# Four-layer graph network: whole-row gathers with kept features in the last layer, and another VectorE order in layer 2

**Profiler page.** How to read it: one execution, slowest core, us unless ns; L and a number is a source line. 1 busy time by engine, 2 the same in 40 slices (tenths; PEclk the granted TensorE clock), 3 DMA queues, 4 the chain that set the end, 5 groups by cost and what they waited for, 6 DMA issues and landing times. The chain is left out here.

```text
span 6466.6 us, 88906 instructions
## 1 busy us (share of the span) xinstructions
PE 3643.2 (56%) x24239; PEld 2656.4 (41%) x24240; DVE 3510.5 (54%) x5907; ACT 1660.1 (26%) x7012; POOL 2721.6 (42%) x2503
## 2 busy tenths in 40 slices
PE   1111112489775111137777686999997867765552
PEld 1111110356552111126565554666665645543332
DVE  3444428542341999977776433122222369995554
ACT  0000002011012111037776100000000359993442
POOL 3777760447540000036664045133221037767773
PEclk9999999999887555568888898999999988887776
DMA  6333320223213111136666133222221147773333
GB/s 219 59 59 59 60 25 3 83 77 109 83 52 139 31 30 26 30 108 191 192 193 149 61 111 113 72 68 84 68 67 58 40 138 229 233 201 93 100 99 105
DMA packets 441885, 632.71 MB, mean 98 GB/s; under 512 B 197178, under 2 KB 323963, under 8 KB 440760
## 3 DMA queue, kind: packets, MB, share of 16 engines
q0 software_dynamic: 176512, 306.93, 18.8%
q1 hardware_dynamic: 178312, 290.98, 14.0%
q10 hardware_dynamic: 86960, 33.59, 2.0%
HBM read 564.11 MB, written 66.96 MB: 98 GB/s over the span
## 5 line engine op out<-in xcount | busy, mean ns | idle before, releaser
L1092 POOL DMA_INDIRECT ge_g<-gat_src,ge_ix x444 | 420.6, 947 | 1219.3 <-PEq L1197 947.3
L373 POOL DMA_INDIRECT counts<-val,idx x392 | 650.0, 1658 | 232.9 <-issue 129.7
L558 PE MATMUL ps<-dc_c,dg_tab 128*128 128x384 f16 x2500 | 693.7, 330 | 50.2 <-DMA dg_tab<-tab 41.9
L559 PE MATMUL ps<-dc_c,dg_tab 128*128 128x256 f16 x2500 | 686.5, 275 | 0.0
L994 DVE CUSTOM_DVE_ANT_0 gm_junk<-gm_ab,gm_mask 128x3200 bf16<-128x3200 f32 x200 | 684.5, 3487 | 0.0
L1959 POOL DMA_INDIRECT as_c<-att_col,ae_ix x416 | 406.5, 977 | 474.0 <-POOLq L123 344.8
L1219 PE MATMUL ps<-ge_m,ge_s 128*128 128x260 f32 x1776 | 496.7, 446 | 185.4 <-ACT ge_m L1190 177.6
L1398 POOL DMA_INDIRECT list<-rec,addr x392 | 385.8, 984 | 423.0 <-POOLq L123 235.4
L352 PE MATMUL ps<-ones,same 128*128 128x1 bf16 x3136 | 124.6, 165 | 764.7 <-DVEq L323 764.7
L1219 PEld LDWEIGHTS ps<-ge_m,ge_s 128*128 128x128 f32 x1776 | 392.5, 225 | 267.7 <-DVE gat_sums L1141 185.0
L2014 ACT ACTIVATE as_j<-as_y 128x129 f32<-128x129 f32 x1664 | 492.4, 298 | 28.5 <-DVE as_y L1987 26.7
(11 more groups left out here) (315 smaller groups left out, 7176.3 us busy)
## 6 DMA issues: line engine op xcount, KB each, us to landing
gin_c<-counts SPq DMA_DIRECT2D x75, 800.0 KB
dc_c<-counts SPq DMA_DIRECT2D x75, 800.0 KB
rows<-src_row SPq DMA_DIRECT2D x49, 512.0 KB, 4.2
rows<-dst_row SPq DMA_DIRECT2D x49, 512.0 KB, 5.1
counts<-zeros SPq DMA_DIRECT2D x25, 800.0 KB, 14.9
gm_c<-counts ACTq DMA_DIRECT2D x25, 800.0 KB, 4.7
tab<-dc_hl POOLq DMA_DIRECT2D x15, 1280.0 KB
ge_lo<-lo SPq DMA_DIRECT2D x74, 192.0 KB
```

The lines of the kernel that those rows point to most:

```text
L373: pool.indirect_dma_start(out=T["counts"], out_offset=bass.IndirectOffsetOnAxis(ap=IX[:, h, k:k + 1], axis=0), in_=VA[:, h, k:k + 1], in_o ...
L558: pe.matmul(ps[:, 0:HALF], w, C[:, q, s % ST, 0:HALF], start=first, stop=end, skip_group_check=True)
L559: m = pe.matmul(ps[:, 512:512 + REST], w, C[:, q, s % ST, HALF:SW], start=first, stop=end, skip_group_check=True)
L1092: pool.indirect_dma_start(out=G[:, n % 2, k, :], out_offset=None, in_=T["gat_src"], in_offset=bass.IndirectOffsetOnAxis(ap=IX[:, c:c + 1], ...
```

**Timings so far.**

| | before |
|---|---|
| median of 3 runs | 6475.22 us (6462.07 to 6477.73) |
| profiled execution: its own time / span | 6468.63 us / 6466.6 us |
| PE, DVE, ACT, POOL busy, share of the span | 56%, 54%, 26%, 42% |
| DMA moved over the span | 632.71 MB, mean 98 GB/s |
| mean granted PE clock | 0.855 of full speed |
| second layer's edge stage, first gather's use to last message | 2841.9 to 3532.6 us |
| last layer's scores, first to last add (L1980) | 5270.6 to 5805.4 us |
| last layer's merge, first gather to last message | 5829.3 to 6385.3 us |

**Reference program.**

```python
def _gat_forward(x, edge_index, W, a, Wo, bo):        # second layer
    h = einsum('ni,hio->nho', x, W)
    e = s_src[src] + s_tgt[tgt];  e = where(e >= 0, e, 0.2 * e)
    ex = exp(e - segment_max(e, tgt)[tgt])
    alpha = ex / (segment_sum(ex, tgt)[tgt] + 1e-16)
    out = segment_sum(h[src] * alpha[:, :, None], tgt)   # [n, 512]
    return elu(out @ Wo + bo)

def head(...):                                        # fourth layer, for each of 4 heads
    feats = maximum(x @ w1 + bb1, 0) @ w2 + bb2          # [n, 64]
    x_cat = concatenate([feats[row], feats[col], elem[:, None]], axis=1)
    hid = maximum(x_cat @ a1 + aab1, 0)                  # [edges, 129]
    e1 = leaky_relu((hid @ a2 + aab2)[:, 0], 0.2)
    w = exp(e1 - max(e1))
    return segment_sum(w[:, None] * feats[col], row) / (segment_sum(w, row) + 1e-10)[:, None]
```

**Patch.** In the last layer `att_col` rows now hold the 516 units and the 256 features (3088 bytes), and a second table, `att_sc`, the units alone. In `att_scores` two chunks of every four gather whole rows; SyncE stores their features in slot order into `spill`, and the slot is filled again only after that store. The other two gather from `att_sc`. In `att_merge` two of four chunks are loaded from `spill` in one transfer and two are gathered from `att_ft`, with four buffers instead of two, and VectorE's work is cut into halves and interleaved. In the second layer VectorE reduces the three parts of the target's scores in one instruction, leaves out the minimum with 0 (padding slots gather a row of their own with scores of -1e30), waits for the six gathers on one semaphore, forms the messages in two instructions, and does the scores of the next group after the messages of this one. In `setup` the two lists are filled from tiles of their own, and the new row is stored.

```diff
@@ -53,6 +53,8 @@
 LN_EPS = 1e-5
 SLOTS = 416
 TN = 125
+KEPT = RING // 2
+FB = 4
 SN = ST * TN
 HALFN = 3 * TN
 RESTN = SN - HALFN
@@ -135,15 +137,17 @@
         "counts": dram("counts", [NP * NP + CRING * P, 1], F16),
         "tab0": dram("tab0", [NP, 2 * D], F16),
         "tab2": dram("tab2", [NP, 2 * F2], F16),
-        "gat_src": dram("gat_src", [NP, GW], F32),
+        "gat_src": dram("gat_src", [NP + 1, GW], F32),
         "list1": dram("list1", [P * SLOT1, 4], F32),
         "lo1": dram("lo1", [SLOT1, P], BF16),
         "gat_at": dram("gat_at", [HEADS, NP], F32),
         "list3": dram("list3", [P * SLOTS, 4], F32),
         "lo3": dram("lo3", [SLOTS, P], BF16),
         "ew3": dram("ew3", [SLOTS, PARTS, P], BF16),
-        "att_col": dram("att_col", [NODES, AW], F32),
+        "att_col": dram("att_col", [NODES, AW + PF], F32),
+        "att_sc": dram("att_sc", [NODES, AW], F32),
         "att_ft": dram("att_ft", [NODES, PF], F32),
+        "spill": dram("spill", [SLOTS // RING, P, KEPT, PF], F32),
         "att": dram("att", [NODES, PF], F32),
     }
     sb = lambda name, shape, dt=F32: nc.alloc_sbuf_tensor(name, shape, dt)
...
@@ -1061,7 +1071,7 @@
     s_self, s_taken, s_taken2, s_st, s_row, s_rused, s_e, s_x, s_s, s_md, s_ma, s_mg, s_acc = (n_(x) for x in (
         "self", "taken", "taken2", "turned", "rows", "rows_used", "scores", "exp", "same", "msg_v", "msg_s", "merged", "acc"))
     s_lo = [n_(f"lo{h}") for h in range(2)]
-    s_g = [[n_(f"in{h}{k}") for k in range(GC1)] for h in range(2)]
+    s_g = [n_(f"in{h}") for h in range(2)]
     RW = PARTS * 2 * HEADS
     lo = T["lo1"].rearrange("(g c) n -> g (c n)", c=GC1)
     with nc.sbuf_tensor("ge_g", [P, 2, GC1, GW], F32) as G, nc.sbuf_tensor("ge_m", [P, 2, GC1, 2, GB + HB], F32) as M, \
@@ -1087,10 +1097,10 @@
             for c in range(SLOT1):
                 n, k = c // GC1, c % GC1
                 if n >= 2:
-                    pool.wait_ge(s_md, c - 2 * GC1 + 1)
+                    pool.wait_ge(s_md, 2 * (n - 2) + k // 3 + 1)
                     pool.wait_ge(s_ma, HB * (c - 2 * GC1 + 1))
                 pool.indirect_dma_start(out=G[:, n % 2, k, :], out_offset=None, in_=T["gat_src"],
-                                        in_offset=bass.IndirectOffsetOnAxis(ap=IX[:, c:c + 1], axis=0)).then_inc(s_g[n % 2][k], 16)
+                                        in_offset=bass.IndirectOffsetOnAxis(ap=IX[:, c:c + 1], axis=0)).then_inc(s_g[n % 2], 16)
 
         def message(h, k, b):
             return (M[:, h, k, b, 0:GB], G[:, h, k, b * GB:(b + 1) * GB])
@@ -1111,18 +1121,14 @@
             def scores(n, h, turn):
                 dve.wait_ge(s_row, n + 3)
                 dve.sem_inc(s_taken, 1)
-                rows = PS[3][:, 512 * h:512 * h + GC1 * RW].rearrange("p (k j w) -> p k j w", k=GC1, j=PARTS)
-                ch(dve.tensor_copy(R[:, :, :], rows[:, :, 0, :]))
-                ch(dve.tensor_tensor(R[:, :, :], R[:, :, :], rows[:, :, 1, :], ALU.add))
-                ch(dve.tensor_tensor(R[:, :, :], R[:, :, :], rows[:, :, 2, :], ALU.add))
+                rows = PS[3][:, 512 * h:512 * h + GC1 * RW].rearrange("p (k j w) -> p k w j", k=GC1, j=PARTS)
+                ch(dve.tensor_reduce(R[:, :, :], rows, AX.X, ALU.add))
                 dve.sem_inc(s_rused, 1)
-                for k in range(GC1):
-                    dve.wait_ge(s_g[h][k], 16 * (turn + 1))
+                dve.wait_ge(s_g[h], 16 * GC1 * (turn + 1))
                 dve.sem_inc(s_taken, 1)
                 ch(dve.tensor_tensor(E[:, 0, :, :], G[:, h, :, GH:], R[:, :, 0:HEADS], ALU.add))
                 ch(dve.scalar_tensor_tensor(out=E[:, 1, :, :], in0=E[:, 0, :, :], scalar=0.2, in1=E[:, 0, :, :], op0=ALU.mult, op1=ALU.max))
-                ch(dve.tensor_tensor(E[:, 0, :, :], E[:, 1, :, :], R[:, :, HEADS:], ALU.subtract))
-                dve.tensor_scalar(X[:, h, :, :], E[:, 0, :, :], 0.0, None, ALU.min).then_inc(s_e, 1)
+                dve.tensor_tensor(X[:, h, :, :], E[:, 1, :, :], R[:, :, HEADS:], ALU.subtract).then_inc(s_e, 1)
 
             def same(n, h):
                 dve.tensor_tensor(S[:, h, :, :], K["iof"][:, :].unsqueeze(1).broadcast_to([P, GC1, P]),
@@ -1140,40 +1146,46 @@
                 o = OUT[:, bass.ds(tile, 1), :, :].rearrange("p a b w -> p (a b) w")
                 dve.tensor_tensor(o, o, PS[q][:, :].rearrange("p (b w) -> p b w", b=2)[:, :, 0:GB + HB], ALU.add).then_inc(s_acc, 1)
 
-            def messages(n, h, ks):
+            def messages(n, h):
                 dve.wait_ge(s_x, n + 1)
                 dve.sem_inc(s_taken, 1)
-                for k in ks:
-                    o, x = message(h, k, 0)
-                    dve.tensor_tensor(o.rearrange("p (h o) -> p h o", h=HB), x.rearrange("p (h o) -> p h o", h=HB),
-                                      M[:, h, k, 0, GB:].unsqueeze(2).broadcast_to([P, HB, HID]), ALU.mult).then_inc(s_md, 1)
-
-            def group(n, h, turn, after, ahead):
-                if ahead:
-                    onehot(n + 1, 1 - h, turn + h)
+                for k in (slice(0, 3), slice(3, GC1)):
+                    dve.tensor_tensor(M[:, h, k, 0, 0:GB].rearrange("p k (h o) -> p k h o", h=HB),
+                                      G[:, h, k, 0:GB].rearrange("p k (h o) -> p k h o", h=HB),
+                                      M[:, h, k, 0, GB:].unsqueeze(3).broadcast_to([P, 3, HB, HID]), ALU.mult).then_inc(s_md, 1)
+
+            def ahead(n, h, turn):
                 scores(n, h, turn)
-                if after:
-                    tiles = tiles_of(n - 1)
-                    add(n - 1, 0, tiles[0])
                 same(n, h)
-                if after:
-                    add(n - 1, 1, tiles[1])
-                messages(n, h, range(2))
-                if after:
-                    add(n - 1, 2, tiles[2])
-                messages(n, h, range(2, GC1))
 
             onehot(0, 0, 0)
-            group(0, 0, 0, False, True)
+            onehot(1, 1, 0)
+            ahead(0, 0, 0)
+            messages(0, 0)
+            onehot(2, 0, 1)
+            ahead(1, 1, 0)
             ch.reset()
-            with dve.Fori(0, NG1 // 2 - 1) as it:
-                group(2 * it + 1, 1, it, True, True)
-                group(2 * it + 2, 0, it + 1, True, True)
+
+            def group(n, h, turn):
+                messages(n, h)
+                tiles = tiles_of(n - 1)
+                for q in range(NQ1):
+                    add(n - 1, q, tiles[q])
+                if not (isinstance(n, int) and n == NG1 - 2):
+                    onehot(n + 2, h, turn + 1)
+                ahead(n + 1, 1 - h, turn + h)
+
+            with dve.Fori(0, NG1 // 2 - 2) as it:
+                group(2 * it + 1, 1, it)
+                group(2 * it + 2, 0, it + 1)
                 ch.reset()
-            group(NG1 - 1, 1, NG1 // 2 - 1, True, False)
-            tiles = tiles_of(NG1 - 1)
-            for q in range(NQ1):
-                add(NG1 - 1, q, tiles[q])
+            group(NG1 - 3, 1, NG1 // 2 - 2)
+            group(NG1 - 2, 0, NG1 // 2 - 1)
+            messages(NG1 - 1, 1)
+            for n in (NG1 - 2, NG1 - 1):
+                tiles = tiles_of(n)
+                for q in range(NQ1):
+                    add(n, q, tiles[q])
 
         @block.scalar
         def _(act):
@@ -1211,7 +1223,7 @@
                 pe.wait_ge(s_s, n + 1)
                 for k in range(GC1):
                     q = k // 2
-                    pe.wait_ge(s_md, GC1 * n + k + 1)
+                    pe.wait_ge(s_md, 2 * n + k // 3 + 1)
                     pe.wait_ge(s_ma, HB * (GC1 * n + k + 1))
                     if k % 2 == 0:
                         pe.wait_ge(s_acc, NQ1 * n + q + 1)
@@ -1717,11 +1729,12 @@
                 sp.dma_start(RT[TN:, j, :, :], VP[:, j, :].unsqueeze(1).broadcast_to([PARTS, TILES, AW])).then_inc(s_vo, 16)
             for t in range(TILES):
                 sp.wait_ge(s_cb, t + 1)
-                sp.dma_start(T["att_col"][t * TN:(t + 1) * TN, :], CB[0:TN, t % 2, 0:AW]).then_inc(s_out[t % 2], 16)
+                sp.dma_start(T["att_col"][t * TN:(t + 1) * TN, :], CB[0:TN, t % 2, :]).then_inc(s_out[t % 2], 16)
+                sp.dma_start(T["att_sc"][t * TN:(t + 1) * TN, :], CB[0:TN, t % 2, 0:AW]).then_inc(s_out[t % 2], 16)
                 sp.dma_start(T["att_ft"][t * TN:(t + 1) * TN, :], CB[0:TN, t % 2, AW:]).then_inc(s_out[t % 2], 16)
             sp.wait_ge(s_vo, 16 * PARTS)
             for h in range(2):
-                sp.wait_ge(s_out[h], 32 * ((TILES + 1 - h) // 2))
+                sp.wait_ge(s_out[h], 48 * ((TILES + 1 - h) // 2))
 
         @block.vector
         def _(dve):
...
@@ -1918,11 +1931,11 @@
     s_w, s_st, s_sum, s_used, s_y, s_e, s_wa, s_taken = (n_(x) for x in (
         "w", "onehot", "sum", "used", "y", "e", "weight", "taken"))
     s_lo, s_ew = [n_(f"lo{h}") for h in range(2)], [n_(f"ew{h}") for h in range(2)]
-    s_c = [n_(f"col{k}") for k in range(ROWC)]
```

(168 more changed lines are left out.)

**After the run.** Run time went up by 0.53%.

The changed kernel took 6505.22 us (median of 5 runs, 6495.60 to 6510.97), the kernel before 6469.55 us (median of 5 runs, 6462.07 to 6477.73). The ratio is 1.0053, with a 95% interval of 1.0038 to 1.0067: slower, by about 36 us.

A forecast was written before the change was run, and what follows sets the result against it. Three stages in sequence, gains and losses adding: VectorE bounding the second layer, the scores and, after GpSimd's gathers are halved, the merge. Sum: 6475 - 75 - 100 + 50 + 10 = 6360 us; range 6280 to 6450.

The forecast's parts named there:

- The second layer, forecast at -75 us: Second layer's edge stage, VectorE nearly serial: 1.1 us less for each of 74 groups, minus 75 us.
- The forecast's own terms: Second layer, savings per group: one reduce 0.5 us, no minimum 0.25, two wide products 0.25, one wait 0.2 to 0.4.
- The stand of 1.8 us before the first add of a group: Second layer, VectorE: about 1.8 us idle per group, read as loading of the tile numbers, expected to stay.
- The exponential was to leave the loop: Second layer: scores running a group ahead take the exponential out of the loop; no separate size given.
- The merge, forecast at -100 us: Last layer's merge, 557 us: half the gathers go, VectorE then bounds at 455 us, minus 100 us.
- GpSimd's pace of 1.33 us a chunk was to go: Last layer's merge: GpSimd's 416 gathers, 996 ns busy and 0.34 us idle, set the pace; half of them go.
- The forecast's other terms, eight steps of 0.35 us: Merge, VectorE per group: four adds, four half-size products and comparisons, near 0.35 us each, within about 4.35 us.
- The scores stage, forecast at +50 us: Last layer's scores, 536 us: 131 KB more moved a chunk, asking about 335 GB/s; 10% longer, plus 50 us.
- That a slot waits for its store: Last layer's scores: a slot waits for its store before it is filled again; no separate size given.
- The rival that the forecast named as its strongest: Scores stage: stores and wide gathers queue, slot loop at 1.8 us a chunk, plus 213 us, about 6520 us; slower overall 0.07.
- The nodes stage, forecast at +10 us: Last layer's nodes: the third store per node tile adds about 10 us.

**Why the prediction was wrong.**

The prediction was 6360 us, in a range of 6280 to 6450 us, with faster at 0.88; the kernel took 6505 us, 36 us more than before. **The main cause is the turn of a slot in the last layer's scores stage.** The change stores the gathered features out of the ring before a slot may be filled again, and with eight slots this loop of gather, store and next gather paced the stage: the stretch grew by 146.5 us. With sixteen slots and everything else as in the change the kernel took 6368 us, 1.6% less than before, and with the eight slots kept but no slot waiting for its store it took 6376 us (one run, of a kernel that stores zeros in place of the features).

**The second layer, forecast at -75 us: the number was right, the means only in part.** With that part alone the kernel took 6394.8 us, 74 us less than before. The forecast's own terms add up to 1.2 to 1.4 us a group, it took 1.1, and 74 groups of 1.1 us are 81 and not 75; from one group's first score add to the next one's, the changed kernel needs 0.94 us less (8.43 instead of 9.37). Three things came otherwise. The stand of 1.8 us before the first add of a group was to stay; it fell to 0.37 us, and the idle time before all these adds from 140.0 to 63.8 us. PE had not held that add before: the product that it reads had ended 3.8 us earlier (median, by the trace's modelled ends). So it is likely the loading of the tile numbers, now behind two products of 0.95 us each; no run varies it alone. The exponential was to leave the loop; VectorE waited 38.6 us for ScalarE before its products, where it was 1.0. And it waited 68.8 us for gathers, where it was 6.0, which the forecast did not have. That gains and losses that were not forecast nearly cancelled is luck.

**The merge, forecast at -100 us: right, with -90 us measured.** GpSimd's pace of 1.33 us a chunk was to go, and VectorE to set 4.35 us a group of four. From the first to the last product there are 456 us for 104 groups, 4.4 us each, of which VectorE stood about 1.5 us before the first of the four adds, where 1.3 us were forecast. (The forecast's other terms, eight steps of 0.35 us, make 4.1 us with that and not 4.35.)

**The scores stage, forecast at +50 us: the step that failed.** That term was 10% on 536 us, for bytes: 335 GB/s asked, and about as much left by 229 to 233 GB/s at seven tenths. That a slot waits for its store was named beside it, but got no time of its own. The bytes were judged well and cost 11 to 14 us: with the stores taken from a fixed tile the DMA engines gave 324 GB/s at a busy share of 0.95. What was mis-sized is the turn of a slot. The rival that the forecast named as its strongest, this loop at 1.8 us a chunk and 6520 us, had the mechanism; measured were 683 / 416 = 1.64 us, against 1.29 before. That its total lies near the 6505 us is luck in part, since it had only 10 us for the nodes stage, which cost 54. The changed kernel's timeline shows one turn (start, length, idle before in brackets), on GpSimd, on VectorE and on SyncE's queue:

```profile
5612.21 1.18 POOL L1984 DMA_INDIRECT as_c<-att_col,ae_ix  x1 [2.02 <-DVE as_y L2006]
5613.69 0.95 POOL L1984 DMA_INDIRECT as_c<-att_col,ae_ix  x1 [0.30 <-issue]
...
5626.19 1.23 POOL L1984 DMA_INDIRECT as_c<-att_col,ae_ix  x1 [3.35 <-DVE as_y L2006]
```

```profile
5617.85 0.68 DVE L2006 TENSOR_TENSOR as_y<-ps,as_c 128x516 f32<-128x516 f32 x1
5620.48 0.69 DVE L2006 TENSOR_TENSOR as_y<-ps,as_c 128x516 f32<-128x516 f32 x1 [1.95 <-DMA as_c<-att_col,ae_ix]
```

```profile
5620.38 0.57 SPq L1960 DMA_DIRECT2D spill<-as_c  x1
```

The first line fills a slot, and the third fills the same slot eight chunks later, 13.98 us after it. Between them lie 1.48 us until the second gather of the pair is issued, 6.69 us until that one has landed and SyncE issues the store of both, 5.07 us until the store has landed, and 0.74 us until GpSimd's next gather. Over the stage's 51 turns like this one the median is 13.2 us, or 1.65 us for each of eight chunks, and VectorE can do one in 1.29.

The profile names VectorE (3.35 us) as what ended GpSimd's wait, but VectorE had finished with the slot at 5618.53 us, 7.7 us before. By the semaphores' times in the trace, 62 of the 63 waits over 0.4 us before these gathers (145 of 147 us) ended 0.74 us after the store's last landing, while VectorE had finished with the slot at least 4.7 us before each of them. The profile puts 45 of these (117 us) down to VectorE, and only 31.6 us in all to the store.

SyncE, which issues the stores, stood in the same stage almost only before them, waiting for gathers:

```profile
SPq L1959 <- DMA as_c<-att_col,ae_ix: 508.6, 99, 6.5
SPq L1950 <- PE ps L2061: 1.0, 2, 0.7
```

So the order of SyncE's queue had no share in it. Of the 146.5 us about 132 to 135 are the turn of the slot (146.5 less the 14 left when no slot waits, and 713.8 less the 578.5 with sixteen slots).

The loop could have been written down from the code, but the trace of before gave no sure sign of a loss. If the load and the store both landed in the 3.8 us of the second layer's gathers, the turn would be about 1.3 + 3.8 + 3.8 with 1 us of steps between, some 10 us (an estimate from these numbers), against 8 x 1.29 = 10.3 us: no loss, but hardly any margin. In the changed kernel, at 260 GB/s, the landings were about 5.6 and 5.0 us.

**The nodes stage, forecast at +10 us: +54 us measured, the second term that was too small.** A third store for each tile of 125 rows was priced as one more short transfer. But these stores are slow for another reason than their number. In a stretch of five tiles' stores the DMA engines were busy at 0.31 and moved 110 GB/s, and ScalarE waited 93.6 us in the stage for its two buffers, where it was 45.2 before the change. With each store cut into 112 and 13 rows the same bytes went at 235 GB/s and a share of 0.75, the wait fell to 16.9 us, and the stage took 214.0 us, less than the 220.1 before the change, which has two stores for each tile. PE's granted clock in the stage was 0.89 of full speed with the change, 0.98 before and 0.99 with the cut stores; its share in the 54 us was not separated, as it came and went with the stores. The Trainium skill, DMA: Bandwidth & Descriptors, section "Why a DMA increments its semaphore by 16 and not by 1", says that a transfer issued from SyncE is spread over the largest number of engines, up to 16, that divides the outer sizes of both sides. By that rule 125 rows use 5 engines of 16, a share of 0.31; the trace agrees, with its 0.31. The same rule gives 112 rows all 16 and 13 rows 13. No view here lists the engines one by one, so the count itself rests on the rule and the busy share.

Put together: -3 - 71 - 90 in the stretches that gained, +146.5 + 54 in those that lost, is +37 us between the two profiled spans. With the two terms at their forecast of +50 and +10 the change would have come out about 104 us faster.

**What to carry to other kernels.**

Where a change adds a step between two fillings of a ring's slot (here a store to memory), add up the whole turn: issue, landing of the load, issue, landing of the store. Divide it by the number of slots and compare that with the pace of the bounding engine; a byte count against the free bandwidth says nothing on this. Take the landings longer than in a quieter kernel (here 5.0 to 5.6 us instead of 3.8), and see whether the turn still has margin. Where an engine waits for several things before an instruction, the profile names one of them: compare the time at which that one was done with the time at which the wait ended before believing it (here VectorE was done 4.7 us or more before, and the store was what ended the wait). Doubling the slots, or storing from another tile, tells it at once.

Where a stage waits for transfers of a number of rows such as 125 at a low DMA share, cut the rows (here 112 and 13 of 125) before blaming their bytes or their number. By the rule of the Trainium skill cited above (DMA: Bandwidth & Descriptors, section "Why a DMA increments its semaphore by 16 and not by 1"), a number of rows that is a multiple of 16 can use all sixteen engines.

**What the runs showed of the hardware that was not expected.**

- Row gathers of 2 and 3 KB and stores of 1 KB pieces together reached 324 GB/s at a DMA share of 0.95, beside VectorE at 483 of 500 us busy; the stage before had 230 GB/s at 0.77. The share is thus not proportional to the rate between kernels (3.3 thousandths per GB/s before, 2.9 here), and 230 GB/s at 0.77 left more room than it seemed. The sizes of the transfers differ between the two.
- In the changed kernel's scores stage the 2 KB gathers landed after 5.1 us and the stores after 5.0 us (medians), at 260 GB/s; the second of a pair of 3 KB gathers took about 5.6 us. The second layer's gathers of the kernel before had 3.8 us at 186 GB/s.
- Six stores instead of three, with the same bytes, shortened the node stage by 60 us, though their number doubled; what changed was how the rows were cut.
